# A spiking-rate encoder with a feed-forward layer behind it: gates on ScalarE for the first groups too, and constant rows added by one fp32 product

**Profile.** The page is one execution under the profiler, slowest core; times in us unless marked ns, Lnnn a source line. Parts: engine busy times, 40 slices in busy tenths (PEclk is TensorE's granted clock), DMA queues, the critical chain, the costliest instruction groups (busy, mean ns, idle before and its releaser), DMA issues.

```text
span 149.9 us, 2752 instructions
## 1 busy us (share of the span) xinstructions
PE 116.1 (77%) x1029; PEld 101.2 (68%) x1029; DVE 120.1 (80%) x167; ACT 99.7 (67%) x172; POOL 33.0 (22%) x44
## 2 busy tenths in 40 slices
PE   0757695505999599968995999599959979999900
PEld 0436474505988498858893988498849868889800
DVE  0599999998959997999999999997999999520000
ACT  3395507510398878899988998869889984554300
POOL 7000003980030403040304032303040313004040
PEclk9999959985799959999999999959999999999985
DMA  3999910899929993999499959995975496400101
GB/s 97 314 389 420 415 56 0 157 188 187 310 39 247 270 319 97 202 269 275 104 237 271 297 97 262 317 379 148 186 134 237 83 184 152 179 4 6 19 3 25
DMA packets 10247, 28.40 MB, mean 189 GB/s; under 512 B 1064, under 2 KB 3954, under 8 KB 10226
## 3 DMA queue, kind: packets, MB, share of 16 engines
q1 hardware_dynamic: 6832, 18.88, 35.1%
q0 software_dynamic: 3328, 9.21, 34.5%
q10 hardware_dynamic: 66, 0.04, 0.1%
HBM read 10.52 MB, written 9.44 MB: 133 GB/s over the span
## 4 chain that ended last, share of the span: by engine, by line
DVE 55%; PE 30%; issue 6%; ACT 3%; POOL 3%; POOLq 0%; DVEq 0%
DVE sums L529 36%; PE ps_h L299 15%; DVE third L548 8%; PE ps_y L304 5%; DVE spikes L568 3%; DVE pick L598 3%; PE ps_x L241 3%; PE ps_s L277 2%; DVE spikes L558 2%; PE ps_y L308 1%; ACT spikes_t L424 1%; PE ps_m L292 1%; POOL out_dram L713 1%; PE ps_m L253 1%; ACT room L418 1%
## 5 line engine op out<-in xcount | busy, mean ns | idle before, releaser
L529 DVE TENSOR_TENSOR_SCAN sums<-rates,v_scan 128x512 f32<-128x512 f32 x64 | 79.9, 1276 | 1.5 <-ACT rates L400 1.5
L299 PE MATMUL ps_h<-slot_in,w_sb 128*128 128x128 f32 x256 | 37.5, 308 | 8.9 <-issue 6.9
L299 PEld LDWEIGHTS ps_h<-slot_in,w_sb 128*128 128x128 f32 x256 | 34.7, 218 | 10.6 <-issue 6.8
L304 PE MATMUL ps_y<-w_sb,hid 128*128 128x256 f32 x144 | 36.6, 404 | 0.0
L400 ACT ACTIVATE rates<-ps_x 128x1024 f32<-128x1024 f32 x32 | 31.4, 1036 | 5.6 <-PE ps_x L241 5.6
L304 PEld LDWEIGHTS ps_y<-w_sb,hid 128*128 128x128 f32 x144 | 27.0, 198 | 5.3 <-issue 2.0
L445 ACT ACTIVATE hid<-ps_h,b_col 128x128 f32<-128x128 f32 x64 | 17.8, 370 | 17.0 <-PE ps_h L299 17.0
L713 POOL DMA_INDIRECT out_dram<-rows_out,row x8 | 14.1, 1764 | 48.6 <-issue 31.2
L745 POOL DMA_DIRECT2D x_sb<-resting x8 | 10.1, 1325 | 62.8 <-PE ps_x L241 41.9
L241 PE MATMUL ps_x<-ident,x_sb 128*128 128x128 f32 x128 | 20.4, 308 | 3.8 <-DMA x_sb<-in_x_dram 3.3
L241 PEld LDWEIGHTS ps_x<-ident,x_sb 128*128 128x128 f32 x128 | 16.2, 159 | 5.6 <-DMA x_sb<-in_x_dram 4.3
(11 more groups left out here) (67 smaller groups left out, 72.1 us busy)
## 6 DMA issues: line engine op xcount, KB each, us to landing
x_sb<-resting POOLq DMA_DIRECT2D x8, 1024.0 KB, 11.7
out_dram<-x_sb SPq DMA_DIRECT2D x16, 512.0 KB, 9.0
x_sb<-in_x_dram SPq DMA_DIRECT2D x15, 512.0 KB, 9.2
w_sb<-in_L_ffn_W_dram SPq DMA_DIRECT2D x2, 1024.0 KB, 9.5
x_sb<-in_x_dram SPq DMA_DIRECT2D x2, 256.0 KB, 3.7
out_dram<-rows_out,row POOLq DMA_INDIRECT x8, 6.3
cond_sb<-in_cond_dram ACTq DMA_DIRECT2D x1, 32.0 KB, 1.7
b_sb<-in_L_ffn_b_dram ACTq DMA_DIRECT2D x1, 4.0 KB
```

The lines of the kernel that those rows point to most:

```text
L299: mm = nc.tensor.matmul(ps_h[i // HALF_I][:, i % HALF_I], w1_sb[:, half, i * P:(i + 1) * P], slot_in[:, half * SLOTS:(half + 1) * SLOTS], ...
L304: return nc.tensor.matmul(ps_y[:], hid[:, i], w2_sb[:, i], start=False, stop=(i == IK - 1))
L529: nc.vector.tensor_tensor_scan(out=sums[:, k % 2, half, b].rearrange("p s c -> p (s c)"), data0=r, data1=r, initial=v0_scan[:, half, bass. ...
```

**Starting point.**

- time, median of 3 runs: 152.95 us (152.31 to 155.59)
- profiled execution: its time, its span: 151.71 us, 149.9 us
- busy: VectorE (DVE): 120.1 us, 80%
- busy: TensorE (PE): 116.1 us, 77%
- busy: ScalarE (ACT): 99.7 us, 67%
- busy: GpSimd (POOL): 33.0 us, 22%
- chain that ended last: DVE 55%, PE 30%, issue 6%, ACT 3%, POOL 3%
- granted TensorE clock, mean; from 28 to 36 us; from 36 to 45 us: 0.927; 0.77; 0.82
- DMA busy share from 20 to 28 us, GB/s: 0.15, 28
- constant rows in the loop, L308, three bf16 instructions: 0.43 us of the chain a group
- outer products, L304, 16 fp32 instructions of the last group: 3.67 us of the chain
- ScalarE idle ahead of L477 (23.35 us) and ahead of the first L445 (39.41 us): 6.05 us, 8.83 us

**Task.**

```python
# x: (32, 256, 256) fp32, cond: (32, 256) fp32; hidden 256, inner 1024
def cond_ref(inputs, initial_state):            # per batch and hidden unit, along the sequence
    rates = relu(inputs) * 0.001
    def step(voltage, rate_t):
        for _ in range(4):
            voltage = voltage + rate_t
            spikes = floor(voltage)
            voltage = voltage - spikes
        return voltage, spikes                  # the spikes of the last of the four substeps
    _, s = lax.scan(step, initial_state, swapaxes(rates, 0, 1))
    return swapaxes(s, 0, 1) / 0.001

def ffn_ref(h, W1, b1, W2, b2):
    return relu(h @ W1 + b1) @ W2 + b2

out = x + ffn_ref(cond_ref(x, cond), W1, b1, W2, b2)
```

**Change tried.** Groups 0 and 1 get their spikes from the two ScalarE gates and the join as the later groups do (the last half of group 7 stays with `make_spikes`); for this, ScalarE's and VectorE's orders ahead of the loop are rewritten. The constant rows of the loop's outer product are one fp32 product (K = 2) instead of three bf16 ones, and GpSimd's five operations that split them into bf16 parts, the memset of `ones_bf` and TensorE's wait for them are gone. For g = 5 alone ScalarE copies the gathered spikes of group 6 before it opens the room gate of group 7.

```diff
             def outer_bias():
-                for part in range(3):
-                    nc.tensor.matmul(ps_y[:], ones_bf[:], bias_parts[:, part], start=(part == 0), stop=False)
+                nc.tensor.matmul(ps_y[:], ones32[0:2], bias_rows[:], start=True, stop=False)
...
             pe.wait_ge(w1_loaded, 16)
-            pe.wait_ge(bias_step, 6)
             for g in range(GROUPS):
...
# ScalarE, open_full
-                act.wait_ge(spikes_made, (g - 1) * PARTS + q + 1)
+                if g:
+                    act.wait_ge(spikes_made, (g - 1) * PARTS + q + 1)
...
# ScalarE, ahead of the loop
-            make_rates(1, 1, 0)
+            act.wait_ge(gate_consts, 2)
+            open_full(0, 0, 0, 0)
+            make_rates(1, 1, 0, [0])
+            open_room(0, 0, 0, 0)
+            make_rates(1, 1, 0, [1])
+            open_full(0, 0, 0, 1)
+            open_room(0, 0, 0, 1)
...
             act.wait_ge(consts_made, CONSTS)
+            open_full(1, 1, 0, 0)
             keep_slot_in(0, 0, 0)
+            open_room(1, 1, 0, 0)
             make_rates(2, 2, 0, [0])
             act.wait_ge(b1_kept, 1)
-            act.wait_ge(gate_consts, 2)
             for g in range(GROUPS):
...
-                if 2 <= g + 1 < GROUPS - 1:
+                if g + 1 < GROUPS - 1:
                     ahead(g, 1, lambda g, k, it: open_full(g, k, it, 1))
                     ahead(g, 1, lambda g, k, it: open_room(g, k, it, 1))
...
                 keep_rows(g, k, it)
-                ahead(g, 2, lambda g, k, it: open_room(g, k, it, 0))
-                if g < GROUPS - 2:
+                if g < GROUPS - 3:
+                    open_room(g + 2, (g + 2) % RING, (g + 2) // RING, 0)
                     ahead(g, 1, keep_slot_in)
+                if g == GROUPS - 3:
+                    ahead(g, 1, keep_slot_in)
+                    ahead(g, 2, lambda g, k, it: open_room(g, k, it, 0))
...
# VectorE, join_gates
-                dve.wait_ge(gate_ready, 2 * ((g - 2) * PARTS + q + 1))
+                dve.wait_ge(gate_ready, 2 * (g * PARTS + q + 1))
...
# VectorE, ahead of the loop
             make_third(0, 0, 0, 1)
-            make_spikes(0, 0, 0, [0])
-            make_spikes(0, 0, 0, [1])
+            join_gates(0, 0, 0, 0)
             tell(0, 0, 0)
-            scans(1, 1, 0, range(0, 3))
+            scans(1, 1, 0, range(0, 2))
+            join_gates(0, 0, 0, 1)
+            scans(1, 1, 0, range(2, 4))
             mark_active(0, 0, 0)
             count_before(0, 0, 0)
-            scans(1, 1, 0, [3])
+            scans(1, 1, 0, [4])
             make_place(0, 0, 0)
-            count_extra(0, 0, 0)
             dve.wait_ge(slot_of_made, 1)
             make_pick(0, 0, 0)
-            scans(1, 1, 0, range(LOTS // 2, 5))
+            count_extra(0, 0, 0)
             make_third(1, 1, 0, 0)
-            scans(1, 1, 0, range(5, LOTS))
+            scans(1, 1, 0, [5, 6])
+            join_gates(1, 1, 0, 0)
+            scans(1, 1, 0, [7])
             reach_of(1, 1, 0)
             make_third(1, 1, 0, 1)
-            make_spikes(1, 1, 0, [0])
-            make_spikes(1, 1, 0, [1])
             tell(1, 1, 0)
             for g in range(GROUPS):
...
-                if 2 <= g + 1 < GROUPS - 1:
+                if g + 1 < GROUPS - 1:
                     ahead(g, 1, lambda g, k, it: join_gates(g, k, it, 1))
...
# GpSimd, after rest(1, 1, 0)
-            nc.gpsimd.tensor_copy(bias_parts[:, 0], bias_rows[:]).then_inc(bias_step, 1)
-            pool.wait_ge(bias_step, 2)
-            nc.gpsimd.tensor_tensor(bias_left[:, 0], bias_rows[:], bias_parts[:, 0], ALU.subtract).then_inc(bias_step, 1)
-            pool.wait_ge(bias_step, 3)
-            nc.gpsimd.tensor_copy(bias_parts[:, 1], bias_left[:, 0]).then_inc(bias_step, 1)
-            pool.wait_ge(bias_step, 4)
-            nc.gpsimd.tensor_tensor(bias_left[:, 1], bias_left[:, 0], bias_parts[:, 1], ALU.subtract).then_inc(bias_step, 1)
-            pool.wait_ge(bias_step, 5)
-            nc.gpsimd.tensor_copy(bias_parts[:, 2], bias_left[:, 1]).then_inc(bias_step, 1)
```

More of the change, by code:

```diff
@@ L89, in ffn_kernel @@
         bias_rows = sb("bias_rows", [2, H])
-        bias_left = sb("bias_left", [2, 2, H])
-        bias_parts = sb("bias_parts", [2, 3, H], BF16)
-        ones_bf = sb("ones_bf", [2, P], BF16)
         b1_col = sb("b1_col", [P, IK])
@@ L143, in ffn_kernel @@
         bias_cleared = sem("bias_cleared")
-        bias_step = sem("bias_step")
         b1_kept = sem("b1_kept")
@@ L672, in _ @@
             nc.gpsimd.tensor_copy(slot_of[:], slot_no[:]).then_inc(slot_of_made, 1)
-            nc.gpsimd.memset(ones_bf[:], 1.0).then_inc(bias_step, 1)
             pool.wait_ge(v0_ready, 5)
```

**Outcome.** The edit saved 2.9% of the run time.

The kernel after took 148.60 us (median of 4 runs, 148.11 to 148.73), the kernel before beside it 153.31 us (152.31 to 155.59): ratio 0.971, with an interval of 0.965 to 0.977. It is faster by 2.9%. The profiled execution took 148.11 us, with a span of 146.2 us against 149.9 us. The kernel before spreads more from run to run than any changed kernel here, 148.7 to 155.6 us over all rounds, and intervals use undisturbed runs only. Three of its 22 executions took 148.7 to 149.5 us, about as long as the kernel after; none of them is among the four above, so the 2.9% are gained over its usual executions. What makes it quick now and then no trace shows.

A forecast was written before the change was run, and what follows sets the result against it. VectorE was taken to decide the gain between 18 and 45 us, then pace the loop; joins 2.2, scans 0.9 and waits 1.8 us make 4.9, less a few tenths about 4.4 us: 148.5 us, range 146.3 to 150.9.

The forecast's parts named there:

- a standstill of 6.56 us: Ahead of TensorE's first inner product: read as the wait for GpSimd's bias parts, whose last cast ends 1.77 us before TensorE starts.
- some 4.5 us earlier: TensorE's start without the standstill: at about 31 us, after which VectorE should no longer wait for TensorE.
- the sum of VectorE's terms: Between 18 and 45 us: savings of 4.9 us together, about 4.4 us left by 45 us, lasting to the end.
- some tenths: Taken off VectorE's 4.9 us by 45 us: a few tenths go to waits for gates.
- The scans' term: Three VectorE scans beside GpSimd's casts took 1.50 us each where 1.19 is usual: 0.9 us comes back.
- The joins' term: On VectorE four fp32 tests become joins, 1.217 to 0.671 us each: 2.2 us less.
- VectorE's waits for TensorE: Before group 1's place, waits of 0.56, 1.26 and 0.44 us mostly vanish: 1.8 us.
- The fp32 product: Constant rows on TensorE: two fp32 instructions at 0.23 us, 0.46 us against 0.43 for three bf16 ones, so neutral.
- The new order for g = 5: Near the end: group 6's inner product about 0.6 us earlier, gate and join about 0.5 us later, taken as zero.
- The way to a slower kernel: Eight added ScalarE gates, 9.8 us, hold back groups 1 and 2: 154 us; slower by over 2% had chance 0.03.

**Why the prediction was right, and where its steps missed.**

**The main cause: TensorE no longer stands ahead of the loop for GpSimd's split of the bias.** The prediction read a standstill of 6.56 us, marked as "issue", as a wait for GpSimd, whose last cast ended 1.77 us before TensorE went on. That was right. With this one wait moved to its first use and nothing else changed, the idle time fell to 0.23 us and the kernel took 148.50 us beside 152.75 us (medians), nearly the whole of what the full change brings (148.60 beside 153.31 us). With the new constant rows alone (one fp32 product, no split, no wait) it took 147.68 us. With nothing but the gates of groups 0 and 1 moved to ScalarE it took 152.85 us, no gain at all. The traces say the same of the stretch from group 0's place to group 1's (`place` gives a group's tokens their slots): 19.02 us before, 16.80 with the wait moved, 15.45 with the new constant rows alone, 15.47 with the whole change. The second step is not the split's price alone: in another execution with the new constant rows alone, where TensorE was slower in this stretch, it was 16.59 us.

**TensorE was to start some 4.5 us earlier.** It started 5.2 us earlier (30.09 instead of 35.27 us), but could use only part of it. Eight instructions on, it waited 1.78 us for VectorE's flags of group 1 (`over`, which mark sums so high that the group would have to be redone exactly), as its next product adds these up. This dependence was in its order all along, hidden by the standstill, and the prediction overlooked it. Measured at that product, TensorE was 4.4 us ahead (32.93 against 37.28 us).

**The step that failed: the sum of VectorE's terms.** The prediction added 2.2 us of joins, 0.9 us of scans and 1.8 us of waits, took off some tenths, and had group 1's place 4.4 us earlier. It came 3.36 us earlier (41.09 instead of 44.45).
- The scans' term was right (0.9 us). With the new constant rows alone, so without GpSimd's split, it took 1.02 us less from group 0's place to group 1's flags. In the kernel before, one sum of three substeps and the three scans beside the split took 0.14, 0.42, 0.08 and 0.36 us longer than such operations elsewhere. Each operation of the split ended just behind a VectorE instruction, whenever it had started: the casts 0.18 to 0.26 us behind its end, the subtractions 0.45 to 0.53 us, in all four kernels that have the split. The page "SBUF — State Buffer" of the Trainium skill, section "SBUF: two separate sides", says that VectorE operations with two SBUF inputs and GpSimd operations that read SBUF lock a shared port pair against each other, the second one standing until the first is done. The traces agree: GpSimd's 1.0 to 1.5 us an operation are then mostly waiting for the VectorE instruction ahead (an estimate from these ends), and VectorE in turn waits only for the short rest, so a scan took up to 1.68 us instead of 1.26.
- The joins' term (a test on VectorE alone replaced by the join of two gates from ScalarE) was the right size as work (13.3 to 11.3 us) and nearly nothing as time. One reason is the order: the join of group 1's first half now stands ahead of the flags that TensorE needs, and waits 0.61 us for ScalarE's gate, which stands behind the copy of the gathered spikes. So the flags came 7.08 us behind group 0's place with the gates and 6.90 us without. The other is that TensorE set what follows: the 24 instructions of its inner product behind the flags took 4.57 us, and VectorE waited out its lead in 0.61 and 0.64 us. Run in the same rounds, the new constant rows with and without the gates took 148.93 and 149.28 us, with spreads of over 2 us each.
- VectorE's waits for TensorE were to vanish almost wholly. Of 2.26 us (0.56, 1.26 and 0.44), 1.25 us stayed, as TensorE was the later one again.

How large the gates' share can get shows where VectorE did not wait for TensorE: with the gates, and 2.94 us for the 24 instructions, it was 6.96 us from the flags to group 1's place, all of them VectorE's work; without the gates, and 3.40 us for them, it was 8.55 us. That is 1.6 us less, of which 0.2 go on the later flags. So an estimate from these rows is that the gates can bring up to 1.4 us there, in executions where the clock allows it; no run has both this clock and the new constant rows with the gates.

**The clock.** While the 24 inner instructions ran, the granted clock was 0.61 of full speed in the kernel after (33.1 to 37.5 us), between its two levels of 1.2 and 2.4 GHz, and 1.00 in the changed kernel with the split and the three bf16 products put back and the wait moved to its first use (33.6 to 36.4 us). In the kernel after TensorE had stood 2.0 us for the one-hot `pick` and 1.8 us for the flags just before, but in the other it had stood as long, 1.8 and 1.9 us, so these waits alone don't tell the two apart. The level changes from execution to execution for the same kernel: the 24 instructions took 3.40 us in one execution of the kernel with the new constant rows alone, and 5.49 us in another. In the steady loop a group takes 14.43 us, and about 1.2 us more where the clock falls. What sets the places of the low stretches no run here shows.

**The fp32 product was called neutral, and it isn't.** Two fp32 instructions held TensorE's chain for 0.62 us where three bf16 ones took 0.43. The prediction took the pace of the large outer product, 0.23 us an instruction, for one that stands alone. It costs nothing in a group that VectorE paces (14.43 us with either). It costs 0.2 us in each group where the clock is low (15.87 against 15.66) and 0.2 us in each of the last two stretches (12.49 against 12.30 us from group 6's place to group 7's, 11.59 against 11.39 us from there to the last copy). The Trainium skill says on its page "FP8 and Floating Point Precision", section "TensorE Precision Notes", that true fp32 takes four passes through the array. That the one fp32 product took longer than three bf16 ones, 0.62 against 0.43 us, agrees with it; the passes themselves no run here shows.

**The new order for g = 5 was called zero, and it costs 0.3 to 0.6 us.** There ScalarE copies group 6's gathered spikes before it opens group 7's gate. The inner product of group 6 starts sooner, but group 7's gate and join come later, VectorE's flags too, and TensorE waits 0.56 us for them. With the old order back, and all else of the change kept, the stretch from group 6's place to group 7's took 12.53 instead of 12.85 us; with bf16 constant rows it was 12.29 instead of 12.86. The prediction saw both sides and weighed them even, without following the join to the flags.

**The way to a slower kernel did not come true.** ScalarE had room for its 8.6 us: its idle times ahead of the resting row and of group 0's hidden layer shrank from 6.05 and 8.83 us to 1.41 us and nearly none. The rates of group 2 were there before VectorE reached them, and only joins waited, 0.9 us in all.

**So the forecast time of 148.5 us was met (148.60) by terms that partly cancelled.** Its sum of 4.4 us stood for a lead that the traces have at 3.36 us at group 1's place and 3.33 us at the last copy. Even that second lead has luck in it: 0.72 us come from the next five groups, where the clock was low in two groups of the kernel before and in one of the kernel after. In the changed kernel with the old order for g = 5, where it was low in two, the last copy came 2.5 us earlier than before (140.28 against 142.80 us). The difference of the two medians is larger, 4.7 us, while the two profiled executions differ by 3.6 us: the kernel before was profiled in one of its quicker executions. How often the clock is low in an execution may be a part of it, but the other executions left only a mean clock each, and that mean does not sort the times: the kernel before took 149.44 us at 0.937 and 153.68 us at 0.940. So it stays open where the rest of the 4.7 us comes from, and that the forecast hit the measured time to 0.1 us is luck.

**What to carry to other kernels.**

A wait belongs ahead of the first instruction that needs what it waits for: here one wait at the head of a loop, for data that was used 8 us later, cost 2.2 us in the stretch around it and 4 us between the medians of the times, while moving it cost nothing. "issue" idle time on an engine is worth a look at what another engine finishes just ahead of its end. Before you add an engine's savings up, follow its next hand-over: work that comes off VectorE is only time if it brings forward what the other engine waits for, here the flags and not the spikes. And a lead that one trace shows has to be split into what the change did and what the clock did in that execution.

**What the runs showed of the hardware.**

- Small operations of GpSimd, 2 partitions by 256 elements in SBUF, took 1.0 to 1.5 us each beside VectorE operations that read two inputs from SBUF. All 20 of them in four kernels ended just behind a VectorE instruction, casts by 0.18 to 0.26 us and subtractions by 0.45 to 0.53 us, and the next VectorE instruction, where it too read two inputs from SBUF, was longer by 0.08 to 0.15 us behind a cast and by 0.36 to 0.43 us behind a subtraction (a scan of 128 x 512: up to 1.68 instead of 1.26 us).
- Where a wait at the head of the loop was the last to end, TensorE's first instruction came 1.8 us behind the last cast (33.50 to 35.27 us; with the gates alone 33.49 to 35.36), with the load of a value and a branch between them in the kernel's text. Where nothing was waited for, the same steps didn't show: 0.23 us or less between the transposes and the inner product.
- A product of K = 2 in fp32, two instructions of 256 columns, held TensorE's chain for 0.62 us at the full clock; a pair in the middle of the 16 of an outer product took 0.46 us.
